# Expert routing decided on logits, expert tables read in fours, and the operand copies of the next layer cut into groups of heads

## The diff under test

The choice of experts no longer waits for the softmax: the two largest logits are marked, and the exponential and the gates come later. Both sets of first-half logits are computed at key tile 5 of unit 14 and the counts at its key tile 7. The chain that makes the rows' places is cut in two. The second half's normalised rows get a buffer of their own, so they don't wait until the first half's are scattered, and chunk 2 is normalised and transposed at the end of the first attention. Owners are loaded four at a time among the tiles, the first four of the second half ahead of the last tile of the first. Three builds instead of two lie among the last tiles. Every build's copies are cut by heads 0-1, 2-3 and 4-7, so 18 transfers instead of 6; those of the first four builds go out by groups, and pairs 0 and 1 wait for their own group alone. The core of the diff:

```diff
+    def row(self, t):
+
+        return self.late[:, t - 2 * TPC, :] if self.late is not None and t >= 2 * TPC else self.b["xn"][:, t % (2 * TPC), :]
...
-    def vector_shift(self, dve, part, bank):
+    def vector_first(self, dve, part, bank):
 
         v = self.nc.vector
         small, narrow, wide, per_tile = self.views(part)
         count = DISPATCH_TILES
         dve.wait_ge(self.s_logit, self.PARTS[part][-1] + 1)
+        dve.wait_ge(self.s_rank, 2 * EXPERTS + 3)
         self.chained(dve, v.tensor_tensor(small["logit"], bank[:, 0:count * EXPERTS].rearrange("p (t e) -> p t e", t=count),
                                           per_tile(self.bias), ALU.add))
         self.chained(dve, v.tensor_reduce(narrow["max"], small["logit"], axis=AX.X, op=ALU.max))
-        v.tensor_tensor(small["logit"], small["logit"], wide("max"), ALU.subtract).then_inc(self.s_shift, 1)
-
-    def vector_first(self, dve, part):
-
-        v = self.nc.vector
-        small, narrow, wide, per_tile = self.views(part)
-        dve.wait_ge(self.s_prob, part + 1)
-        dve.wait_ge(self.s_rank, 2 * EXPERTS + 3)
-        self.chained(dve, v.tensor_reduce(narrow["sum"], small["prob"], axis=AX.X, op=ALU.add))
-        self.chained(dve, v.reciprocal(narrow["inv"], narrow["sum"]))
-        self.chained(dve, v.tensor_tensor(small["prob"], small["prob"], wide("inv"), ALU.mult))
-
-        self.chained(dve, v.tensor_reduce(narrow["p1"], small["prob"], axis=AX.X, op=ALU.max))
-        self.chained(dve, v.tensor_tensor(small["mark"], small["prob"], wide("p1"), ALU.is_equal))
+        self.chained(dve, v.tensor_tensor(small["mark"], small["logit"], wide("max"), ALU.is_equal))
         self.chained(dve, v.tensor_tensor(small["mark"], small["mark"], per_tile(self.rank), ALU.mult))
         self.chained(dve, v.tensor_reduce(narrow["first"], small["mark"], axis=AX.X, op=ALU.max))
         self.chained(dve, v.tensor_tensor(small["sel1"], small["mark"], wide("first"), ALU.is_equal))
...
 
         v = self.nc.vector
         small, narrow, wide, per_tile = self.views(part)
-        self.chained(dve, v.scalar_tensor_tensor(out=small["rest"], in0=small["sel1"], scalar=-2.0, in1=small["prob"],
+        self.chained(dve, v.scalar_tensor_tensor(out=small["rest"], in0=small["sel1"], scalar=BELOW, in1=small["logit"],
                                                  op0=ALU.mult, op1=ALU.add))
         self.chained(dve, v.tensor_reduce(narrow["p2"], small["rest"], axis=AX.X, op=ALU.max))
         self.chained(dve, v.tensor_tensor(small["mark"], small["rest"], wide("p2"), ALU.is_equal))
...
         self.chained(dve, v.tensor_tensor(small["sel2"], small["mark"], wide("first"), ALU.is_equal))
         v.tensor_tensor(self.chosen[:, :, :], small["sel1"], small["sel2"], ALU.add).then_inc(self.s_chosen, 1)
...
+    def vector_shift(self, dve, part):
+
+        v = self.nc.vector
+        small, narrow, wide, per_tile = self.views(part)
+        v.tensor_tensor(small["logit"], small["logit"], wide("max"), ALU.subtract).then_inc(self.s_shift, 1)
+
     def vector_gates(self, dve, part):
 
         v = self.nc.vector
         small, narrow, wide, per_tile = self.views(part)
         s = self.part_tiles(part)
+        dve.wait_ge(self.s_prob, part + 1)
+        self.chained(dve, v.tensor_reduce(narrow["sum"], small["prob"], axis=AX.X, op=ALU.add))
+        self.chained(dve, v.reciprocal(narrow["inv"], narrow["sum"]))
+        self.chained(dve, v.tensor_tensor(small["prob"], small["prob"], wide("inv"), ALU.mult))
+        for j, name in enumerate(("p1", "p2")):
+            self.chained(dve, v.tensor_tensor(small["mark"], self.sel[:, j, s, :], small["prob"], ALU.mult))
+            self.chained(dve, v.tensor_reduce(narrow[name], small["mark"], axis=AX.X, op=ALU.add))
...
+    def vector_starts(self, dve, part, bank):
 
         v = self.nc.vector
-        s = self.part_tiles(part)
         count = DISPATCH_TILES
         square = [P, EXPERTS, EXPERTS]
         totals = bank[:, self.COUNTS:self.COUNTS + EXPERTS]
...
+    GROUPS = ((0, 2), (2, 4), (4, 8))
+    FIRST = 4
...
     def wait_copied(self, engine, m):
-        engine.wait_ge(self.s_copied[m % len(self.s_copied)], OPERAND_COPIES * (1 + m // len(self.s_copied)))
+        transfers = (1 if m < self.FIRST else 3) + (0 if m < len(self.s_copied) else 1 if m - len(self.s_copied) < self.FIRST else 3)
+        engine.wait_ge(self.s_copied[m % len(self.s_copied)], OPERAND_COPIES * transfers)
+        if m < self.FIRST:
+            for n in range(2):
+                self.wait_group(engine, n)
+
+    def wait_group(self, engine, n):
+        engine.wait_ge(self.s_group[n], OPERAND_COPIES * self.FIRST)
...
+    def copy_group(self, queue, m, n, signal):
+
+        _, half, c, which = self.place(m)
+        first, last = self.GROUPS[n]
+        for i, product in enumerate(PRODUCTS1):
+            queue.dma_start(self.arenas[half][DF * i:DF * (i + 1), which, first:last, CH * c:CH * (c + 1)],
+                            self.slot(m)[DF * first:DF * last, product[which], :]).then_inc(signal, 16)
+
+    def first_copies(self, queue):
+
+        for n in range(len(self.GROUPS)):
+            for m in range(self.FIRST):
+                queue.wait_ge(self.s_lo, m + 1)
+                self.copy_group(queue, m, n, self.s_group[n] if n < 2 else self.s_copied[m])
+
     def copies(self, queue, m):
 
-        _, half, c, which = self.place(m)
         queue.wait_ge(self.s_lo, m + 1)
         if m >= len(self.s_copied):
             self.wait_copied(queue, m - len(self.s_copied))
-        for i, product in enumerate(PRODUCTS1):
-            queue.dma_start(self.arenas[half][DF * i:DF * (i + 1), which, :, CH * c:CH * (c + 1)],
-                            self.slot(m)[:, product[which], :]).then_inc(self.s_copied[m % len(self.s_copied)], 16)
+        for n in range(len(self.GROUPS)):
+            self.copy_group(queue, m, n, self.s_copied[m % len(self.s_copied)])
...
-    NEXT_TURN, NEXT_LOGITS, NEXT_COUNTS, THIRD_RSTD = 4, {5: 0, 6: 1}, 1, 6
+    NEXT_TURN, NEXT_LOGITS, NEXT_COUNTS, NEXT_EXP = 4, 5, 7, 0
+    THIRD_RSTD, THIRD_TURN = 4, 7
...
-                if u == UNITS - 2 and kt in NEXT_LOGITS:
-                    router.tensor(pe, 0, NEXT_LOGITS[kt], next_logits)
-                if last and kt == NEXT_COUNTS:
+                if u == UNITS - 2 and kt == NEXT_LOGITS:
+                    for c in range(2):
+                        router.tensor(pe, 0, c, next_logits)
+                if u == UNITS - 2 and kt == NEXT_COUNTS:
                     router.tensor_counts(pe, 0, next_logits)
+                if last and kt == THIRD_TURN:
+                    pe.wait_ge(s_red, turn_of_output(UNITS - 2) + 1)
+                    next_norm.tensor(pe, 2, [pair_banks[0][:, 1, :], None])
...
-        router.vector_shift(dve, 0, next_logits)
-        router.vector_first(dve, 0)
+        router.vector_first(dve, 0, next_logits)
         router.vector_second(dve, 0)
-        router.vector_gates(dve, 0)
+        router.vector_shift(dve, 0)
+        router.vector_starts(dve, 0, next_logits)
         router.vector_spots(dve, 0, next_logits)
         router.vector_owners(dve, 0)
         dve.wait_ge(s_added, UNITS - GROUPS)
         next_norm.statistics(dve, 2)
         dve.wait_ge(s_added, UNITS - 2)
         add_result(UNITS - 2)
+        router.vector_gates(dve, 0)
+        next_norm.normalise(dve, 2)
+        next_norm.vector_copy(dve, 2, [pair_banks[0][:, 1, :], None])
         add_result(UNITS - 1)
...
-    LOAD_AFTER = 18
-
-    TURNS, COPIED, LOGITS, SHIFT, EXP, FIRST, SECOND, COUNTS, SPOTS = {0: 2, 1: 3}, {1: 2, 2: 3}, 3, 4, 5, 6, 7, 8, 9
-
-    ADDS = {6: 0, 7: 1, 9: 2, 10: 3, 12: 4, 13: 5, 15: 6, 16: 7}
-    STATISTICS, RSTD, NORMALISE, TURN = {10: 0, 16: 1}, 17, 18, 19
-    BUILD = {21: 0, 22: 1}
+    LOAD_AFTER = 21
+    OWNERS = 4
+
+    TURN3, COPIED, LOGITS, FIRST, SECOND, COUNTS, STARTS, SPOTS = 1, 2, 3, 4, 5, 6, 7, 8
+
+    ADDS = {6: 0, 7: 1, 8: 2, 9: 3, 11: 4, 12: 5, 14: 6, 15: 7}
+    STATISTICS, RSTD, NORMALISE, TURN, EXP = {10: 0, 15: 1}, 16, 17, 18, 16
+    BUILD = {20: 0, 21: 1, 22: 2}
...
-        for m in range(4):
-            operands.copies(sp, m)
+        operands.first_copies(sp)
...
+        def load_owners(h, first):
+            pe.wait_ge(router.s_owner, h + 1)
+            last = min(first + OWNERS, S)
+            _, values_of = nc.values_load_multi_w_load_instructions(
+                router.owner[0:1, h, first:last], engines=[mybir.EngineType.PE], min_val=0, max_val=EXPERTS - 1,
+                skip_runtime_bounds_check_because="an owner counts the true ones of seven comparisons")
+            return list(values_of)
+
+        following = load_owners(0, 0)
         for h in range(2):
             base = S * h
-            pe.wait_ge(router.s_owner, h + 1)
-            _, owners = nc.values_load_multi_w_load_instructions(
```

(97 more changed lines are left out.)

## What the kernel has to compute

```
x = x + attn0(ln(x))     # softmax attention, 16 heads of 8, one shared K and V head
x = x + moe(ln(x))       # 8 experts, top 2
x = x + attn1(ln(x))     # Taylor-feature causal attention, 16 heads of 16, V heads of 64
x = x + ffn(ln(x))       # dense SiLU block, 384 hidden

# moe
logits = x @ router_w.T + router_b
probs  = softmax(logits)
top_p, top_i = top_k(probs, 2);  top_p = top_p / sum(top_p)
y[e] = (silu(x @ gate_w[e]) * (x @ up_w[e])) @ down_w[e]
out  = sum over the two chosen experts of top_p * y[e]

# attn1, per head
A = tril(1 + q.k/4 + (q.k)^2/32);  y = A @ v;  y = y * rsqrt(mean(y*y) + eps) * g
out = concat(y) @ Wo.T
```

## The kernel as it stood

| | us |
|---|---|
| median of 3 runs | 903.21 (902.01 to 904.09) |
| the profiled execution's own time | 904.3 |
| its span in the trace | 902.6 |
| TensorE busy | 803.8 (89%) |
| VectorE busy | 663.6 (74%) |
| ScalarE busy | 582.7 (65%) |
| GpSimd busy | 298.8 (33%) |

### Profiler output for the unedited kernel

How to read it: one execution, slowest core, us unless ns; L and a number is a source line. 1 busy time by engine, 2 the same in 40 slices (tenths; PEclk the granted TensorE clock), 3 DMA queues, 4 the chain that set the end, 5 groups by cost and what they waited for, 6 DMA issues and landing times.

```text
span 902.6 us, 15662 instructions
## 1 busy us (share of the span) xinstructions
PE 803.8 (89%) x5578; PEld 311.4 (35%) x5578; DVE 663.6 (74%) x1114; ACT 582.7 (65%) x1033; POOL 298.8 (33%) x337
## 2 busy tenths in 40 slices
PE   5799999999999999678698168999999998999897
PEld 2122222232222223145465122233323722322396
DVE  6999999989999994246366138886887389788543
ACT  4069999888999997633245136676876187677522
POOL 2023024403102204604450518543673065344400
PEclk8579999999999999979799769999999999999999
DMA  2301414001123000121421932530550054000001
GB/s 58 42 2 28 85 22 79 18 2 25 19 87 137 2 2 3 44 82 57 121 75 30 128 39 50 75 39 1 70 71 1 1 70 70 1 1 1 0 1 47
DMA packets 43771, 38.12 MB, mean 42 GB/s; under 512 B 5424, under 2 KB 42224, under 8 KB 43632
## 3 DMA queue, kind: packets, MB, share of 16 engines
q1 hardware_dynamic: 41144, 32.47, 19.7%
q0 software_dynamic: 2048, 4.20, 1.8%
q10 hardware_dynamic: 504, 0.46, 0.4%
HBM read 14.50 MB, written 9.18 MB: 26 GB/s over the span
## 4 chain that ended last, share of the span: by engine, by line
PE 56%; DVE 15%; issue 9%; POOL 7%; ACT 7%; DMA 4%; SPq 1%; ACTq 1%; DVEq 0%; POOLq 0%
PE bank L811 11%; PE bank L802 10%; PE bank L1734 9%; DVE tops L1097 5%; PE pair L1716 5%; POOL sorted_x L365 3%; PE bank L1755 3%; PE pair L1403 3%; ACT probs L1805 3%; DVE probs L1878 2%; ACT probs L992 2%; PE pair L779 2%; PE pair L1987 2%; PE bank L498 2%; PE bank L1747 2%
## 5 line engine op out<-in xcount | busy, mean ns | idle before, releaser
L1097 DVE TENSOR_REDUCE tops<-pair 128x1 f32<-128x1024 f32 x256 | 296.0, 1218 | 18.4 <-PE pair L779 15.5
L992 ACT ACTIVATE probs<-bank 128x512 f32<-128x512 f32 x512 | 275.8, 595 | 33.9 <-PE bank L802 29.4
L1805 ACT ACTIVATE probs<-pair 128x1024 f32<-128x1024 f32 x192 | 152.0, 807 | 97.5 <-PE pair L1716 96.4
L811 PE MATMUL bank<-probs,v_op 128*32 128x256 f32 x2048 | 165.1, 395 | 5.6 <-ACT work L1005 5.1
L779 PE MATMUL pair<-k_op,first_arena 56*128 56x512 bf16 x480 | 149.6, 394 | 4.6 <-DVE tops L1097 2.7
L802 PE MATMUL bank<-first_arena,k_op 59*128 59x512 bf16 x480 | 148.6, 383 | 0.0
L1878 DVE TENSOR_SCALAR probs<-probs 128x1024 f32<-128x1024 f32 (+3 forms) x160 | 114.4, 722 | 24.8 <-ACT probs L1805 24.3
L1734 PE MATMUL bank<-probs,xnT 128*64 128x512 f32 (+3 forms) x512 | 118.6, 542 | 3.4 <-DVE probs L1878 3.2
L1873 DVE SCALAR_TENSOR_TENSOR probs<-probs,tri 128x256 f32<-128x256 f32 x128 | 76.6, 598 | 55.0 <-ACT probs L1805 53.8
L1646 POOL TENSOR_TENSOR square_sb<-work 128x512 f32<-128x512 f32 x32 | 37.7, 1179 | 151.1 <-ACT work L1814 150.9
L811 PEld LDWEIGHTS bank<-probs,v_op 128*32 128x32 f32 x2048 | 40.5, 108 | 111.6 <-ACT probs L992 72.8
(11 more groups left out here) (221 smaller groups left out, 1028.0 us busy)
## 6 DMA issues: line engine op xcount, KB each, us to landing
second_arena<-parts SPq DMA_DIRECT2D x48, 128.0 KB, 4.3
first_arena<-parts SPq DMA_DIRECT2D x36, 128.0 KB, 4.6
first_arena<-parts SPq DMA_DIRECT2D x49, 64.0 KB
sorted_y<-work SPq DMA_DIRECT2D x46, 64.0 KB, 1.9
first_arena<-early SPq DMA_DIRECT2D x12, 128.0 KB, 13.6
x<-x_in SPq DMA_DIRECT2D x4, 256.0 KB, 3.1
gate_up_sb<-gate_w SPq DMA_DIRECT2D x8, 128.0 KB, 4.3
gate_up_sb<-up_w SPq DMA_DIRECT2D x8, 128.0 KB, 4.2
```

The costliest lines, as they stand in the source:

```text
L811: mm = nc.tensor.matmul(banks[2][32 * h:32 * h + 32, cols], v_op[:, tile, :], probs[:, 2 * (kt % 2) + h // 2, h % 2, cols], start=(kt == 0 ...
L992: nc.scalar.activation(probs[:, 2 * (kt % 2) + h // 2, h % 2, :], bank[:, :], ACT.Exp, scale=SCALE0 / COPIES0).then_inc(s_exp, 1)
L1097: nc.vector.tensor_reduce(tops[:, u, t, h:h + 1], pair_banks[turn % 2][:, :, :], axis=AX.XY, op=ALU.max).then_inc(s_red, 1)
L1805: nc.scalar.activation(probs[:, i % 4, :, q0:CH], pair_banks[i % 2][:, :, q0:CH], ACT.Square, bias=1.0, scale=0.25).then_inc(s_square, 1)
```

## Forecast, written ahead of the run

It took three serial stretches around the expert tiles, where TensorE waits, to bound the kernel where the change acts. The terms 6 + 7 + 5 - 5 + 13 - 2 = 24, with another 1, gave 25 us: 878 us, range 868 to 889.

## On the chip

Slower: a run takes 0.78% more time than it did.

The changed kernel takes 910.99 us (median of 5 executions, 907.77 to 911.34) against 903.21 (902.01 to 904.09). The ratio is 1.0078, with a 95% interval of 1.0058 to 1.0099.

What follows compares the result with a forecast made beforehand.

Steps and rivals of the forecast that it cites:

- The first boundary: Start of the first half's experts: earlier logits, no wait for the exponential and a shorter chain save 6 us.
- The middle: Between the halves: second-half scatters 20 us after the first tile, not 29, save about 7 us, plus 4.76 at the owners.
- The owners loaded among the tiles: In both halves' tile loops: loading owners there gives about 5 us back, as TensorE has little slack.
- The end: Before the second attention: a quarter of the bytes and earlier issues start pair 0 about 13 us sooner.
- the third build among the tiles: At the last tiles before the second attention: another 1 us gained.
- The later builds: In the second attention: 2 us lost to ScalarE waiting at builds 4 to 7, whose slots are freed later.
- The strongest way to the other side: Twelve later builds: 18 issues each stall ScalarE and TensorE 2.5 us, losing 30 us, 908 us; chance of slower 0.03.

## Afterwards

### Why the prediction was wrong

The prediction was 878 us, 25 faster; the kernel took 910.99, 7.8 slower. The main cause is that two costs ate the gain. TensorE's granted clock fell to 1.2 GHz for the last 40 us of the first attention, and 18 transfers instead of 6 for each of the later builds made the second attention wait for its operands. With the router's matmuls placed as before the change, so that the clock held, the kernel took 898.79 us against 904.42 for the kernel before beside it. With the copies of builds 4 to 15 whole as well, it took 885.69, a ratio of 0.9798 (0.9775 to 0.9821). That last kernel leaves the heads of these builds mixed, so it shows what the two costs are worth and is no finished version; whole copies with the heads in order were not run.

- **The first boundary, 6 us expected: the step that failed.** The prediction counted the earlier logits, the missing exponential and the shorter chain, and said that the first attention's own end leaves room. It took for granted that this end stays where it is, at 377 us. But the 16 logits matmuls, 8 columns wide, now ran in a row for 1.95 us; 2.0 us after them the clock fell from 2.4 to 1.2 GHz and stayed there until 393.5. The attention's last transposes came at 394.37 instead of 376.70, and the first gate and up 11.0 us later. In the kernel before, the same bunching alone made 913.68 us of 904.40, with the same fall. Keeping the logits apart in the changed kernel wasn't enough: it took 895 to 898 us in three executions and 906 to 909 in four. In the profiled one of the four the counts, placed earlier, made TensorE wait 1.29 us, and the clock fell 1.2 us after the counts. With both placements undone it held, and the boundary stood at 388.64, neither gained nor lost. So the saving and the loss hung on the same placement. What the earlier placement would gain with the clock held was not profiled; with the logits apart the last scatter started 4.3 us earlier than before, which is near the 6.
- **The clock's two states.** The Trainium skill, "TensorE: Matmul & The Clock Gate", section "What's actually happening", says that the array's clock has two states, 1.2 and 2.4 GHz, that the slow one is the default and that activity releases it. The trace agrees on the two: 1.00 and 0.50 in whole stretches, and score pairs of 0.60 and 1.03 us. On the same page of the Trainium skill, the section "Why this matters for your kernels" names idle gaps between matmuls as what to avoid. Here the clock fell without one: TensorE was recorded busy for 2.00 of 2.00 us in the slices around the fall, and the measurement decides.
- **The middle, 7 us expected: right.** It gained 7.3 (57.7 us from the first gate and up to the second half's, now 50.4). The wait for 23 owners is gone, and the last tile, not the scatters, now sets the start of the second half. The owners loaded among the tiles cost less than the 5 us allowed: a tile normally follows the last by 1.63 us, and one batch of four adds about 0.36, which over the ten batches of the two halves is an estimated 3.6.
- **The end, 13 us and 1 more: right in size, with half of its reason.** From the second half's first gate and up to the first scores the kernel took 67.7 us in place of 80.6, a gain of 12.9. The prediction gave two reasons: a quarter of the bytes, and copies of three builds that go out before the last build is done. The first did it: the last of pair 0's copies landed 1.94 us after its issue, in place of 14.19, which is 12.3 of the 12.9. The second brought almost nothing. The prediction read 501.53, where the chain enters the copies' queue, as the first issue before the change; the queue had begun at 496.94, which left less to gain. After the change the first copy was issued behind the last tile's store, 50.3 us after the second half's first gate and up in place of 50.6, and only 6 of the 24 issues had been made when the last build was done at 503.8 us. That the size came out was in part luck. What the third build among the tiles is worth wasn't measured alone.
- **The later builds, 2 us of loss allowed: mis-sized.** The second attention lost 15.8. The prediction allowed the 2 us for ScalarE at builds 4 to 7, where it did wait 2.7; for builds 8 to 15 it allowed nothing, and named stalls there only as the way to the other side. There ScalarE waited another 8.8 us for copies and TensorE 3.8. What decides is the time from a build's last step to the landing of its copies, set against the time until its slot is used again: build 8's copies, 18 issues of 0.63 us and the last one's landing, ended 15.0 us after it was ready, and ScalarE came to build 10, in the same slot, after 10.1. With the later builds in six transfers again, and the fallen clock left as it was, the second attention took 376.2 us in place of 391.5.
- **The strongest way to the other side**, stalls of 2.5 us at each of the twelve later builds and 30 us lost, was the right mechanism at half its size: 15.8 us were lost, and it needed the clock's 11 beside it to make the kernel slower.

### What to carry to other kernels

Ask of a serial stretch made shorter what the stretch beside it runs on. Here the clock held, in the profiled executions, where the small routing matmuls were spread among larger ones and TensorE waited at most 0.35 us among them; it fell behind 16 of them in a row, and behind a wait of 1.29 us. Cut a transfer into groups only where a consumer waits for the first group; where none does, count the issues against the time between two producers and against when the source slot is used again, not against the whole stage. Before you count on copies that go out early, look at what stands ahead of them in their queue. Where executions of one kernel fall into two groups, read the granted clock of each stretch before looking for another cause.

### What the runs showed of the hardware

In one and the same loop of scores and values the clock has two lasting states. In the kernel before, the last unit ran at 1.00 to its end. In the kernel after, once the clock had fallen at 352.6 us, the same instructions stayed at 0.50 for 40 us, though TensorE's records showed no idle time. The time from the end of the 16 logits matmuls to the fall varied: 2.0 us in this profile, 0.6 in the kernel before with the logits together, and under 0.1 in the changed kernel with the later builds whole. In the kernel after, the clock rose only at the end of the last 16 value matmuls, which ran without scores between them:

```profile
390.00:392.00 2.00, 2.00 (x16) 0.92 (x12) 0.27 (x1) 0.34 (x1) 0.00 (x0) 0.50 0.24 58
392.00:394.00 2.00, 1.56 (x16) 0.40 (x8) 0.43 (x1) 0.37 (x1) 0.00 (x0) 0.61 0.00 0
394.00:396.00 2.00, 0.93 (x5) 0.56 (x5) 0.86 (x4) 0.23 (x1) 0.00 (x0) 1.00 0.00 0
```

(Stretches of the kernel after: length, then busy us and instructions of TensorE, its weight loads, VectorE, ScalarE and GpSimd, the granted clock, DMA share and GB/s.) In the changed kernel with the logits apart it was still 0.50 from 390 to 395 us, behind the same matmuls. Why a stretch without idle records lowers the clock in one placement and not in another stays open.

One issue of a copy held SyncE's queue for 0.59 us, and the next started 0.63 us after it, for 32 KB as for 64 KB. So the number of transfers, and not their bytes, set the 11.4 us that a build's 18 copies kept the queue.
